# One order of gathers and scatters on GpSimd for another: a round mixed by chunk

### Which function is being tuned?

```python
# embedding: three tables of 25000 rows of 128 floats
combined = concat([ngram_embed(tokens, t, n) for t, n in zip(tables, (2, 3, 4))])
h = einsum('bsk,dk->bsd', combined, proj_w) + proj_b
# attention with decaying weights over earlier positions
h = h + attention(layernorm(h))
# experts
xf = layernorm(h)
top_vals, top_idx = top_k(xf @ w_gate.T, 6)
weights = softmax(top_vals)
y_e = (silu(xf @ w1[e].T) * (xf @ w3[e].T)) @ w2[e].T      # for each chosen e
h = h + sum_over_the_six(weights * y_e) + shared_expert(xf)
```

### Which lines change?

POOL's round is written in four parts, one for each chunk c: the six gathers of y rows of chunk c, then the four gathers of the embeddings of table c (for c below 3), then the six scatters of chunk c. The waits stand before the first instruction that needs them. Counts, buffers and semaphores are the same; the other engines' programs are unchanged.

```diff
-            def embed(s):
-                if s >= 2:
+            def embed(s, n):
+                if s >= 2 and n == 0:
                     pool.wait_ge(s_emb_ps, NGRAMS * (s - 1))
-                for n in range(NGRAMS):
-                    if s == 0:
...
+                for c in range(CHUNKS):
+                    at = s * CHUNKS + c
+                    pool.indirect_dma_start(gath[:, s % 2, n, c, :], None, emb[n],
...
+            def send(s, c):
+                g = GROUP_OF[s]
+                if c == 0:
+                    if s == FIRST[g] and g >= 2:
+                        loads_of_x(g - 2, pool)
...
+                    pool.wait_ge(s_idx, s + 1)
+                for k in range(TOP_K):
+                    pool.indirect_dma_start(x_dram[g % 2], bass.IndirectOffsetOnAxis(ap=idx[:, s, c, k:k + 1], axis=0),
+                                            xn2[:, s % XN_RING, c, :], None).then_inc(s_sent[s % XN_RING], 16)
...
             for t in range(ROUNDS):
-                if t + 1 < SEQS:
-                    embed(t + 1)
-                for s in dispatch[t]:
-                    send(s)
-                for s in combine[t]:
-                    for c in range(CHUNKS):
+                for c in range(CHUNKS):
+                    for s in combine[t]:
                         fetch(s, c)
+                    if t + 1 < SEQS and c < NGRAMS:
+                        embed(t + 1, c)
+                    for s in dispatch[t]:
+                        send(s, c)
```

More of the change, by code:

```diff
@@ L429, in _ @@
             pool.tensor_tensor(dcol[:, 2:3], dcol[:, 0:1], dcol[:, 1:2], ALU.pow).then_inc(s_pow, 1)
-            def embed(s):
-                if s >= 2:
+            def embed(s, n):
+                if s >= 2 and n == 0:
                     pool.wait_ge(s_emb_ps, NGRAMS * (s - 1))
-                for n in range(NGRAMS):
-                    if s == 0:
-                        pool.wait_ge(s_ids, n + 1)
-                    for c in range(CHUNKS):
[L438 to L446, removed]
-                if s == 0:
[L448 to L453, removed]
+                if s == 0:
+                    pool.wait_ge(s_ids, n + 1)
@@ new lines, in embed @@
+                for c in range(CHUNKS):
+                    at = s * CHUNKS + c
+                    pool.indirect_dma_start(gath[:, s % 2, n, c, :], None, emb[n],
+                                            bass.IndirectOffsetOnAxis(ap=ids[:, n, at:at + 1], axis=0)
+                                            ).then_inc(s_gath[s % 2][n], 16)
+            def send(s, c):
[3 more added lines that the diff above has]
+                        loads_of_x(g - 2, pool)
+                    if s == 0:
+                        pool.wait_ge(s_zeroed, 32)
+                    pool.wait_ge(s_idx, s + 1)
+                for k in range(TOP_K):
+                    pool.indirect_dma_start(x_dram[g % 2], bass.IndirectOffsetOnAxis(ap=idx[:, s, c, k:k + 1], axis=0),
+                                            xn2[:, s % XN_RING, c, :], None).then_inc(s_sent[s % XN_RING], 16)
@@ L465, in fetch @@
                                             ).then_inc(s_y_got[r % YG_RING], 16)
-            embed(0)
+            for n in range(NGRAMS):
+                embed(0, n)
             pool.memset(zeros, 0.0).then_inc(s_zero, 1)
```

### What does the profiler show before the change?

The page is one execution under the profiler, slowest core; times in us unless marked ns, Lnnn a source line. Parts: engine busy times, 40 slices in busy tenths (PEclk is TensorE's granted clock), DMA queues, the critical chain, the costliest instruction groups (busy, mean ns, idle before and its releaser), DMA issues.

```text
span 2791.0 us, 48716 instructions
## 1 busy us (share of the span) xinstructions
PE 1744.6 (63%) x13146; PEld 1365.5 (49%) x13146; DVE 1512.6 (54%) x6153; ACT 614.8 (22%) x1394; POOL 1852.1 (66%) x1940
## 2 busy tenths in 40 slices
PE   4665657777677676657665766666665655564650
PEld 3444445556555555445554555545554444443440
DVE  5546555556576665566556665566664324434332
ACT  1221212233222222212222222222221111111110
POOL 6235776555777777777777777777777773777206
PEclk8777768888888887877887887778785666766565
DMA  6201137767777776667675776667677786777662
GB/s 259 113 23 36 51 88 210 206 195 199 215 217 213 208 214 196 190 179 212 195 207 158 217 205 194 187 179 211 186 223 221 225 232 191 227 226 204 192 175 59
DMA packets 632258, 511.90 MB, mean 183 GB/s; under 512 B 65329, under 2 KB 598578, under 8 KB 629426
## 3 DMA queue, kind: packets, MB, share of 16 engines
q1 hardware_dynamic: 570546, 382.84, 47.0%
q0 software_dynamic: 61440, 125.95, 16.2%
HBM read 340.76 MB, written 167.77 MB: 182 GB/s over the span
## 4 chain that ended last, share of the span: by engine, by line
POOL 42%; issue 18%; SPq 16%; PE 10%; DVE 7%; DMA 4%; DVEq 1%; ACT 0%; POOLq 0%; ACTq 0%
POOL x_dram L452 18%; POOL y_got L463 16%; POOL gath L439 8%; SPq L373 7%; SPq L374 6%; DMA x_rows<-x_dram 4%; PE ps_u L970 2%; SPq L367 2%; PE ps_x L833 1%; PE ps_b L871 1%; SPq L384 1%; PE ps_y L980 1%; DVE res L789 1%; PE ps_e L935 1%; DVE xn L649 1%
## 5 line engine op out<-in xcount | busy, mean ns | idle before, releaser
L452 POOL DMA_INDIRECT x_dram<-xn,idx x768 | 749.4, 976 | 375.8 <-issue 231.1
L463 POOL DMA_INDIRECT y_got<-y_dram,idx x768 | 729.9, 950 | 355.4 <-issue 232.3
L833 PE MATMUL ps_x<-ident,x_rows 128*128 128x128 f32 x1344 | 284.5, 350 | 683.5 <-DMA x_rows<-x_dram 455.8
L833 PEld LDWEIGHTS ps_x<-ident,x_rows 128*128 128x128 f32 x1344 | 196.5, 177 | 792.8 <-DMA x_rows<-x_dram 498.4
L970 PE MATMUL ps_u<-x_cols,w_exp 128*64 128x128 f32 x5376 | 512.8, 352 | 0.2 <-DVE hid L802 0.2
L439 POOL DMA_INDIRECT gath<-emb,ids x384 | 366.6, 955 | 192.1 <-issue 115.7
L970 PEld LDWEIGHTS ps_u<-x_cols,w_exp 128*64 128x64 f32 x5376 | 404.9, 179 | 81.5 <-issue 81.5
L497 ACT ACTIVATE gated<-ps_u 128x256 f32<-128x256 f32 x336 | 129.1, 384 | 1318.4 <-PE ps_u L970 1295.5
L798 DVE COPY x_cols<-ps_x 128x512 f32<-128x512 f32 x336 | 231.2, 688 | 326.1 <-PE ps_x L833 323.3
L789 DVE SCALAR_TENSOR_TENSOR res<-y_got,weight,res 128x128 f32<-128x128 f32 x768 | 270.4, 352 | 241.4 <-DMA y_got<-y_dram,idx 179.3
L980 PE MATMUL ps_y<-w_exp,hid 64*128 64x128 f32 x2688 | 307.9, 360 | 2.8 <-DVE hid L802 2.8
(11 more groups left out here) (150 smaller groups left out, 1975.3 us busy)
## 6 DMA issues: line engine op xcount, KB each, us to landing
w_exp<-experts SPq DMA_DIRECT2D x1344, 128.0 KB
x_rows<-x_dram SPq DMA_DIRECT2D x336, 256.0 KB
y_dram<-y_rows SPq DMA_DIRECT2D x336, 256.0 KB
x_dram<-y_rows SPq DMA_DIRECT2D x2, 10240.0 KB, 45.1
x_dram<-xn,idx POOLq DMA_INDIRECT x768
y_got<-y_dram,idx POOLq DMA_INDIRECT x768
out<-res SPq DMA_DIRECT2D x32, 256.0 KB, 3.2
gath<-emb,ids POOLq DMA_INDIRECT x384
```

Source lines behind the costliest of these rows:

```text
L452: pool.indirect_dma_start(x_dram[g % 2], bass.IndirectOffsetOnAxis(ap=idx[:, s, c, k:k + 1], axis=0), xn2[:, s % XN_RING, c, :], None).the ...
L463: pool.indirect_dma_start(y_got[:, r % YG_RING, k, :], None, y_dram[g % 2][0:QUADS[g] * QUAD * P, :], bass.IndirectOffsetOnAxis(ap=idx[:, ...
L833: last = pe.transpose(chunk(dst, c), part, ident[:, :])
```

### How fast was the old version?

| | |
|---|---|
| time, median of 3 | 2785.97 us (2784.74 to 2790.7) |
| the profiled execution | 2792.83 us, span 2791.0 us |
| POOL busy | 1852.1 us, 66% |
| PE busy | 1744.6 us, 63% |
| DVE busy | 1512.6 us, 54% |
| ACT busy | 614.8 us, 22% |
| mean granted TensorE clock | 0.761 |
| chain that ended last | POOL 42%, issue 18%, SyncE's queue 16%, PE 10%, DVE 7% |
| indirect transfers | 768 scatters, 768 gathers of y, 384 gathers of embeddings |

### What happened to the run time?

The kernel now needs 6.5% more time.

| | before | after |
|---|---|---|
| time, median | 2787.38 us (2784.74 to 2790.7, 4 runs) | 2968.38 us (2963.9 to 2971.51, 4 runs) |
| ratio to before | | 1.0648, 95% interval 1.0629 to 1.0666 |
| profiled execution, span | 2792.83, 2791.0 us | 2963.9, 2961.9 us |
| POOL busy | 1852.1 us | 1857.6 us |
| mean granted TensorE clock | 0.761 | 0.748 |

What follows compares the result with a forecast made beforehand. The prediction took POOL's issuing to bound the kernel where the change acts; border losses of 33, 81 and 47 us sum to 161, so 2786 + 161 = 2947 us, range 2910 to 2995.

Steps and rivals of the forecast that it cites:

- POOL's issuing bounds the full rounds at about 76 us: Full rounds: 60 gathers and scatters of 0.95 to 0.98 us, 0.30 us between, take about 76 us; counts stay.
- 27 us of idle POOL at a border: Each border: 24.5 us from first x load to last store's landing, with the scatters' landing an estimated 27 us idle.
- 33 us lost at the first border: First border: gathers wait until 680 us, then 60 issues follow, where before 48 followed the idx at 662; about 33 us.
- Three more borders give 81 us: The three borders after the first: idle POOL at each, 81 us lost in all.
- The last two, where the quads begin to set the pace, cost 47 us together: Last two borders: POOL's rounds get shorter, quads set the pace, and delayed scatters cost about 47 us together.
- The sum, 161 us: Whole kernel: the losses at all borders add to 161 us, so 2786 + 161 = 2947 us.
- The other side: Borders: stores keep enough distance, none waits, y rows through the whole round free VectorE; about 2775 us; chance of faster 0.06.

### Why was the prediction right, and which term was mis-sized?

Four sequences form a group (two in each of the last two groups); its rows go through the experts in quads, each of four blocks of 128 rows. A border is the round in which POOL begins to gather a group's y rows and the quads of the next group begin.

The main cause of the 6.5% is a wait at each border that the changed order makes. In the changed order the last scatter of the new group is the last instruction of one POOL round, and the first gather of the old group's y rows opens the next. Between the two lies SyncE's program: it waits for the scatters, loads four quads of the new group and only then has the old group's last y store behind it. In the profile that is 26.4 us of idle POOL from the last scatter of round 16 to the first gather of round 17, and 25.5 to 26.4 us at each of rounds 17, 21, 25, 29 and 33, 129.5 us in all; with the first border, at round 13, POOL is 173.1 us late by round 34. POOL, whose issuing filled the rounds before, has nothing to catch up with.

The steps of the prediction:

- *POOL's issuing bounds the full rounds at about 76 us, and the change leaves the counts alone.* Right. A scatter took 981 ns where it had taken 976, a gather of y 953 where it had taken 950, and each late start stays: from round 14 to 36, POOL's rounds between borders keep their distance to those of before within 1 us.
- *27 us of idle POOL at a border, from 24.5 us between the first x load and the landing of the last store, and the landing of the scatters.* Right: 25.5 to 26.4 us of idle POOL at the five borders from round 17 to 33, and 25.6 to 26.6 us of later start at each. With the pipeline of quads emptied at each group's end, which frees the stores from the next group's loads and leaves POOL's order alone, the waits of these five borders vanished and the kernel took 2843.18 us.
- *33 us lost at the first border.* This is the term that was mis-sized: round 14 starts 42.0 us later. The prediction counted only the border, and took the rounds without a combination as unchanged. In those, POOL waits for the first sequence's indices; before, all twelve gathers of embeddings were issued ahead of that wait; in the changed order four are, and the other eight cost 10 us behind it (the wait was 36.9 us and became 46.9). With the first 13 rounds alone in the old order the kernel took 2953.72 us, 15 us less, and round 14 started 30.1 us late.
- *Three more borders give 81 us.* Measured 79.1 (42.0 to 121.1 us late).
- *The last two, where the quads begin to set the pace, cost 47 us together.* Measured 52.0 (121.1 to 173.1). The size was near, but the reason does not hold: POOL still set the pace at rounds 29 and 33, waited 25.5 and 25.6 us there as at the others, and kept the whole delay. The quads set the pace only after that. The border of round 37 delays POOL by 25 us more, but POOL is ahead of the quads there, and by round 44 it is given back.
- *The sum, 161 us.* POOL's last rounds start 172.1 us late, and the spans of the two profiled executions differ by 170.9. The medians differ by 181 us: the profiled execution of before is 2 us above the highest of its four timed runs, and that of after is at the lowest of its four. The time of 2968.38 us lay within the range, 21 us above the 2947 predicted: 9 of these are the first border (42 less 33), 5 the last two (52 less 47) less 2 for the three between, and most of the rest is that difference of 10 us between the medians and the traces.
- *The other side: the stores keep enough distance, and y rows that arrive through the whole round free VectorE.* VectorE's wait for y rows did fall, from 179.3 us to 48.5, but it went into other waits (for TensorE's transposed x rows 323.3 us became 556.9), since POOL sets the pace. With the mixing kept only in rounds that touch no border (nine full ones and three without embeddings), the kernel took 2789.29 us against 2785.67 of before: the mixing neither costs nor brings anything worth naming.

That it is the order at the border and not the mixing is shown from two more sides. Without any mixing, but with gathers of y first and scatters last, the kernel took 2951.85 us with six waits for y stores at the same borders, 25.9 to 27.5 us each from round 17 on. With only the border rounds in the old order it took 2827.43 us, and with only the rounds ahead of them 2838.13 us; in both the waits of rounds 17 to 33 were gone but for one of 3.1 us. The first of the two also prices the late scatters alone: the first x rows of the group of round 33 are loaded 39 us later than before, with POOL itself 10 us late, TensorE waits up to 20.1 us for them (6.8 before), and some 23 us of the shift show in the later rounds, where the quads set the pace. With the scatters of the rounds ahead of borders put back, no such shift is added.

What stays open: the 10 us between the traces' difference and that of the medians, which no single execution shows; and why the old order in the first 13 rounds gave back 12 us by round 14 and 13 by the end, where the wait before the first index explains 10 (another 0.8 us lay between the two traces before that wait).

### What carries over to other kernels?

Where an engine issues in order and is the bottleneck, read its program across the edge of the loop: count the issues between the last producer of one round and the first consumer of the next, and compare them with the whole chain that lies between, here scatter, four loads and a store, 26 us or 21 issues of 1.27 us. A consumer may hang on a producer that has nothing to do with its data, because a third engine's program has them in one line. Spreading kinds of work evenly is free only if it leaves that distance.

### What did the runs show of the hardware?

Interleaving indirect gathers and scatters in groups of four and six left POOL's time for each as it was: 977 and 951 ns (scatter, gather) with the mixing away from the borders, 974 and 952 ns with none, 981 and 953 ns with all. Most of the few ns are where the kind changes: in the changed kernel the 120 scatters that follow a gather took 1004 ns on average and the other 648 took 976. In one round the first scatter behind gathers (986.08 us) took 1.00 us and the next two 0.98 and 0.97:

```profile
984.83 0.94 POOL L462 DMA_INDIRECT y_got<-y_dram,idx  x1 [0.30 <-issue]
986.08 1.00 POOL L451 DMA_INDIRECT x_dram<-xn,idx  x1 [0.30 <-issue]
987.38 0.98 POOL L451 DMA_INDIRECT x_dram<-xn,idx  x1 [0.30 <-issue]
988.67 0.97 POOL L451 DMA_INDIRECT x_dram<-xn,idx  x1 [0.30 <-issue]
```
